# Two gated cross-attention layers: the products beside the attention units in another order

**Profiler page.** The page is one execution under the profiler, slowest core; times in us unless marked ns, Lnnn a source line. Parts: engine busy times, 40 slices in busy tenths (PEclk is TensorE's granted clock), DMA queues, the critical chain, the costliest instruction groups (busy, mean ns, idle before and its releaser), DMA issues.

```text
span 1052.4 us, 18637 instructions
## 1 busy us (share of the span) xinstructions
PE 1008.4 (96%) x7262; PEld 557.7 (53%) x7262; DVE 642.4 (61%) x1109; ACT 652.8 (62%) x739; POOL 644.6 (61%) x348
## 2 busy tenths in 40 slices
PE   9999999999999998999999999999899999988887
PEld 4555444444554554555655556555555555555553
DVE  6989949754225554655655565556555565567767
ACT  5786534422124685766768666667776666777764
POOL 4477778333000677866668866667975576878771
PEclk9999999999999998999999999999999999999999
DMA  9887664752312999999999999999999999999995
GB/s 337 253 305 223 185 216 130 174 97 53 91 60 68 185 210 222 209 210 189 200 195 184 225 211 202 199 208 172 217 210 209 195 202 172 167 208 195 181 197 160
DMA packets 521179, 198.04 MB, mean 188 GB/s; under 512 B 485876, under 2 KB 503988, under 8 KB 521092
## 3 DMA queue, kind: packets, MB, share of 16 engines
q1 hardware_dynamic: 521092, 196.86, 90.2%
HBM read 59.24 MB, written 13.63 MB: 69 GB/s over the span
## 4 chain that ended last, share of the span: by engine, by line
PE 76%; DMA 6%; POOL 5%; DVE 4%; SPq 4%; issue 3%; ACT 2%; DVEq 0%; ACTq 0%; POOLq 0%
PE ps L602 35%; PE ps L859 11%; PE ps L818 10%; PE ps L882 9%; PE ps L884 5%; PE ps L838 2%; POOL region_y L1825 2%; DMA region_q<-region_q 2%; SPq L556 2%; DVE p_max L1660 1%; DMA region_o<-region_y 1%; SPq L550 1%; PE ps L624 1%; DMA ln_t<-stage 1%; POOL region_w L1825 1%
## 5 line engine op out<-in xcount | busy, mean ns | idle before, releaser
L1825 POOL TENSOR_TENSOR region_y<-p,region_b 128x1536 f16<-128x1536 f32 x128 | 397.2, 3103 | 264.2 <-ACT region_b L1055 225.6
L1326 ACT ACTIVATE p<-ps,p_max 128x1536 f32<-128x1536 f32 x128 | 197.1, 1540 | 166.5 <-DVE p_max L1660 166.3
L1660 DVE TENSOR_REDUCE p_max<-ps 128x1 f32<-128x1536 f32 x128 | 224.7, 1755 | 74.4 <-PE ps L838 50.2
L882 PE MATMUL ps<-region_q,region_c 128*128 128x192 f16 x1536 | 212.2, 249 | 4.0 <-DMA region_o<-region_y 2.9
L1055 ACT ACTIVATE region_b<-p 128x1536 f16<-128x1536 f32 x128 | 189.7, 1482 | 27.4 <-DMA region_c<-region_b 19.1
L884 PE MATMUL ps<-region_q,region_o 128*128 128x96 f16 x1536 | 206.6, 208 | 0.0
L859 PE MATMUL ps<-region_q,region_c 128*128 128x512 f16 x768 | 187.0, 380 | 0.0
L882 PEld LDWEIGHTS ps<-region_q,region_c 128*128 128x128 f16 x1536 | 152.5, 99 | 26.8 <-issue 12.0
L602 PE MATMUL ps<-region_w,region_q 128*128 128x512 f16 x576 | 141.8, 393 | 22.5 <-DMA region_q<-region_q 15.8
L884 PEld LDWEIGHTS ps<-region_q,region_o 128*128 128x128 f16 x1536 | 152.2, 99 | 12.4 <-issue 0.8
L818 PE MATMUL ps<-ln_t,region_w 128*128 128x512 f16 x576 | 131.5, 379 | 0.0
(11 more groups left out here) (163 smaller groups left out, 1209.0 us busy)
## 6 DMA issues: line engine op xcount, KB each, us to landing
stage<-ctx_in SPq DMA_DIRECT2D x16, 512.0 KB, 4.5
stage<-ctx_t_in SPq DMA_DIRECT2D x15, 512.0 KB, 8.7
stage<-wq_in SPq DMA_DIRECT2D x16, 384.0 KB, 4.2
stage<-wo_in SPq DMA_DIRECT2D x16, 384.0 KB, 4.1
k_scratch<-region_o SPq DMA_DIRECT2D x12, 384.0 KB, 5.8
region_q<-k_scratch SPq DMA_DIRECT2D x8, 576.0 KB, 5.4
region_q<-v_scratch SPq DMA_DIRECT2D x8, 576.0 KB, 4.5
x_res<-x_in SPq DMA_DIRECT2D x8, 512.0 KB, 8.7
```

The costliest lines, as they stand in the source:

```text
L882: nc.tensor.matmul(bank(6, VW), pt_hi[:, m % PT, i, :], v_head[:, b, i, :], start=i == 0, stop=False, skip_group_check=True)
L1326: nc.scalar.activation(p32[:, m % 2, :], rows, ACT.Exp, bias=p_max[:, m % 4:m % 4 + 1], accum_out=den[:, m % 4:m % 4 + 1]).then_inc(e32_ok, 1)
L1660: nc.vector.reduce_max(p_max[:, m % 4:m % 4 + 1], rows, axis=AX, negate=True).then_inc(max_ok, 1)
L1825: return nc.gpsimd.tensor_tensor(out, a, b, op)
```

**Timings so far.**

| | before |
|---|---|
| device time, median | 1056.58 us |
| profiled execution | 1054.23 us, span 1052.4 us |
| mean granted TensorE clock | 0.987 |
| TensorE busy | 1008.4 us (96%) |
| VectorE / ScalarE / GpSimd busy | 61% / 62% / 61% |
| attention units | about 350 to 1020 us of the span |

**Computes.**

```python
x = x + jnp.tanh(g_xattn[0]) * _L0_xattn_ref(_layernorm(x, axis=-1), ctx_4096, ...)
x = x + jnp.tanh(g_ffn[0]) * _L0_ffn_ref(_layernorm(x, axis=-1), ...)
x = x + jnp.tanh(g_xattn[1]) * _L1_xattn_ref(_layernorm(x, axis=-1), ctx_4096, ...)
x = x + jnp.tanh(g_ffn[1]) * _L1_ffn_ref(_layernorm(x, axis=-1), ...)
...
def _L1_xattn_ref(latents, context, Wq, Wk, Wv, Wo):
    H, KV, HD = (16, 4, 96)
    hidden = jnp.concatenate([context, latents], axis=1)
    q = (latents @ Wq.T).reshape(b, q_len, H, HD)
    k = (hidden @ Wk.T).reshape(b, s_len, KV, HD)
    v = (hidden @ Wv.T).reshape(b, s_len, KV, HD)
    ...
    scores = jnp.einsum('bkgqd,bksd->bkgqs', q, k) * scale
    attn = jax.nn.softmax(scores.astype(jnp.float32), axis=-1).astype(q.dtype)
    out = jnp.einsum('bkgqs,bksd->bkgqd', attn, v)
    ...
    return out @ Wo.T
```

**Change tried.** Only the order is changed; every product is still made. In the tables the key is the unit in its stage. The units without side work were 0 and 12, and are 0 and 4 (in the last stage, where the tables of the fourth layer also fill units, the output products stand in other units). The products 0 to 3 move from units 11, 13, 14 and 15 to 12 to 15, in plain order, so wo_place is dropped. The second and third query product move to units 8 to 11. The weights' splits and loads move one unit ahead, the key loads begin at unit 0 and wait for the scores of the stage before and not for its value products. TensorE waits for one more count (wo_free, 60) before one product after the loop.

```diff
@@ -276,14 +276,14 @@
 
 
 
-        Q_AT = {1: (0, 0), 2: (0, 1), 5: (1, 0), 6: (1, 1), 9: (2, 0), 10: (2, 1)}
-        Q_AT_FIRST = {2: (0, 0), 3: (0, 1), 5: (1, 0), 6: (1, 1), 7: (2, 0), 9: (2, 1)}
+        Q_AT = {1: (0, 0), 2: (0, 1), 8: (1, 0), 9: (1, 1), 10: (2, 0), 11: (2, 1)}
+        Q_AT_FIRST = {2: (0, 0), 3: (0, 1), 5: (1, 0), 7: (1, 1), 9: (2, 0), 11: (2, 1)}
         V_AT = {0: 2, 1: 3}
-        WO_AT = {3: 4, 4: 5, 7: 6, 8: 7, 11: 0, 13: 2, 14: 1, 15: 3}
-        WO_AT_LAST = {1: 4, 2: 5, 5: 6, 6: 7, 9: 0, 10: 1, 13: 2, 14: 3}
-        WO_SPLIT, WQ_SPLIT = {8: 0, 9: 1, 10: 2, 11: 3}, {12: 0, 13: 1, 14: 2, 15: 3}
-        WQ_LOAD, WO_LOAD = {9: 0, 10: 1, 11: 2, 12: 3}, {3: 0, 4: 1, 5: 2, 6: 3}
-        KV_LOAD = {1: 0, 2: 1, 7: 2, 8: 3, 13: 4}
+        WO_AT = {3: 4, 5: 5, 6: 6, 7: 7, 12: 0, 13: 1, 14: 2, 15: 3}
+        WO_AT_LAST = {2: 4, 3: 5, 5: 6, 6: 7, 10: 0, 11: 1, 14: 2, 15: 3}
+        WO_SPLIT, WQ_SPLIT = {7: 0, 8: 1, 9: 2, 10: 3}, {12: 0, 13: 1, 14: 2, 15: 3}
+        WQ_LOAD, WO_LOAD = {8: 0, 9: 1, 10: 2, 12: 3}, {3: 0, 4: 1, 5: 2, 6: 3}
+        KV_LOAD = {0: 0, 1: 1, 2: 2, 7: 3, 13: 4}
         LAST = NU - UPS
         STATS4 = {-2: 0, 0: 1, 3: 2, 7: 3, 11: 4, 15: 5}
         NORM4 = {-1: 0, 1: 1, 4: 2, 8: 3, 12: 4}
@@ -293,7 +293,7 @@
         CHOOSE_REST = {4: 0, 6: 1, 9: 2, 13: 3}
         TURN_W = {5: 0, 8: 1, 10: 2, 14: 3}
         SCALE_X = {5: 0, 8: 1, 10: 2, 14: 3}
-        MIX = {7: (0, 0), 8: (0, 1), 11: (1, 0), 12: (1, 1), 15: (2, 0)}
+        MIX = {7: (0, 0), 8: (0, 1), 9: (1, 0), 12: (1, 1), 13: (2, 0)}
         STORE = {9: 0, 13: 1}
 
         def wo_n(g):
@@ -322,9 +322,6 @@
             if w is None or (w >= 4 and t == 0):
                 return None
             return 8 * (t - 1 if w >= 4 else t) + w
-
-        def wo_place(w):
-            return w + {1: 1, 2: -1}.get(w % 8, 0) if w < 8 * (TS - 1) else w
 
         def o_at(m):
             return (m - 7) // 4 if m >= 7 and m % 4 == 3 else None
@@ -524,7 +521,7 @@
 
             def turn_o(k):
                 if k >= 2:
-                    sp.wait_ge(wo_ready, max(wo_place(2 * k - 4), wo_place(2 * k - 3)) + 1)
+                    sp.wait_ge(wo_ready, 2 * k - 2)
                 sp.wait_ge(o_lo_ok, k + 1)
                 sp.dma_start_transpose(o_t[:, k % 2, :, :, :].rearrange("p h j q -> p (h j) q"),
                                        o_cast[:, :, :].rearrange("p h n -> p (h n)")).then_inc(o_ld[k % 2], 16)
@@ -563,7 +560,7 @@
                 piece = KV_LOAD.get(u)
                 if piece is not None and t < TS - 1:
                     if piece == 0 and t > 0:
-                        sp.wait_ge(pv_ok, UPS * t)
+                        sp.wait_ge(sc_ready, UPS * t)
                     if piece < 3:
                         load_k(t + 1, piece)
                     elif piece == 3:
@@ -986,6 +983,7 @@
             pe.wait_ge(o_ok, NU - 4)
             turn_last(0, 30, (0, 1, 2))
             pe.wait_ge(fin_ok, 5)
+            pe.wait_ge(wo_free, 60)
             expert_mix(7, 2, 1)
             weigh(NU - 3)
             pe.wait_ge(lt_lo, 1)
@@ -1650,7 +1648,7 @@
             def add_out(at, w):
                 i = TPB * (w // 8 % B) + w % 8 // 2
                 xh = x_tile(i, (w % 2) * 512, 512)
-                dve.wait_ge(wo_ready, wo_place(w) + 1)
+                dve.wait_ge(wo_ready, w + 1)
                 nc.vector.scalar_tensor_tensor(xh, bank(at), tg[:, 1:2], xh, ALU.mult, ALU.add
                                                ).then_inc(wo_free, 1)
 
@@ -1677,7 +1675,7 @@
                                                ALU.mult, ALU.add).then_inc(o_ok, 1)
 
             def expert_stats(i):
-                dve.wait_ge(wo_free, wo_place(8 * (TS - 2) + 2 * i + 1) + 1)
+                dve.wait_ge(wo_free, 8 * (TS - 2) + 2 * i + 2)
                 stats(i, LN4)
 
             def logits(at, i):
```

**Outcome.** Change in run time: -0.38%.

The changed kernel takes 1052.58 us (median of 8 runs, 1050.36 to 1054.34) against 1056.15 us of the kernel before in the same comparison (8 runs). The ratio is 0.9962, 95% interval 0.9944 to 0.9981: faster, but by 0.4%, where 1.7% was forecast (1039 against 1056.6 us). The time lies outside the range of the prediction.

What follows compares the result with a forecast made beforehand. TensorE was taken to set the attention loop's pace; its waits of 15.8 and 5.4 us, together 21.2 us, would go, less 4 us taken off, so 1056.6 less about 17 gave 1039 us, range 1033 to 1050.

Steps and rivals of the forecast that it cites:

- TensorE sets the pace of the attention loop: Attention loop: TensorE is busy without a break outside its waits, so only its waiting, 21.2 us, can go.
- 15.8 us for the turned output: Products with the output weights wait 15.8 us, 7 times, for the turned attention output; three units' distance removes this.
- 5.4 us for the split weights' low halves: TensorE's wait for the weights' low halves on GpSimd, 5.4 us, 3 times; split one unit earlier, used one later, it goes.
- The one of the seven waits that the prediction could not place: One of the seven waits for the turned output, not placed at a moved product; part of the reason for taking off 4 us.
- I took off 4 us: Deduction from 21.2 us: one unplaced wait, and last-stage waits for turned probabilities that two empty units in a row may bring.
- the one microsecond that I had named and not counted: First stage, granted clock 0.94: a smoother stream may win a microsecond there, left out of the sum.
- The sentence on the other side: Turns fill the DMA queues; TensorE meets them later, 3 us in each of 8 stages, ending at 1059 us; slower 0.03.
- one unit more of room: Last stage: its first output products get one unit more before use, an empty one of 3.44 us.

**Why the prediction was wrong.**

The kernel was forecast to fall from 1056.6 to 1039 us; it fell to 1052.6 us, from 1056.2 us in the same comparison. Faster was right, the forecast gain was more than four times the measured one.

- **What bounds the loop.** The prediction said that TensorE sets the pace of the attention loop and that its waits can simply be taken out. This is the step that failed. It holds only without the loads: with the loads of weights, keys and values cut to small pieces (the results are then wrong, every instruction and DMA stays), every stage from the second to the seventh took 81.0 us without a single wait, and the kernel 1037.1 us. In the real kernel a second chain, the transposing DMAs of the probabilities behind SyncE's queue, is in part of each stage slower than TensorE: over units 3 to 5 of the stages with output-weight loads, two turns and the load took 5.15 us of the queue a unit on average, against TensorE's 81.0 / 16 = 5.06 us, and 4.58 us with small loads. TensorE's old waits had hidden it.
- **The waits that were to go.** The prediction counted 15.8 us for the turned output and 5.4 us for the split weights' low halves as gone. They went: neither has a row left among TensorE's waits after the change. Three units of distance instead of two was enough. The one of the seven waits that the prediction could not place was at a moved product like the others: five stood at unit 13 of other stages, two at units 1 and 13 of the last one, and all seven products moved one unit later.
- **What was taken off for waits that come back.** I took off 4 us, for one wait that I could not place and for the last stage. In the first seven stages (a stage is 16 units) 16.4 us of these waits were removed and the sum of TensorE's waits fell only from 19.3 to 15.6 us: 12.7 us came back under other names, 11.0 us of the new sum for the turned low halves, where there had been 1.9 us. Less time at half clock (a granted clock of 0.50 for 10.2 instead of 20.4 us) gave back up to half of the difference, about 5 us, against the one microsecond that I had named and not counted. Together the seven stages gained 7.3 us.
- **The main cause** of the missing gain is thus the DMA traffic beside the turns, and for the loop it is shown: cutting the loads alone, with every instruction kept, made the changed kernel 15.5 us faster, from 1052.6 to 1037.1 us; cutting only the output weights' loads made it 3.3 us faster. Of its 15.6 us of waits in the first seven stages 6.1 us were left with all loads small, all of them in the first stage, where most loads had stayed whole; for the waits there the cause is open. Nor is it known what small loads would have given the old order, and whether the longer issues in SyncE's queue or the later landings weigh more. The sentence on the other side had this mechanism, turns in full DMA queues that TensorE meets later, but as the unlikely case, and at 3 us in each stage. It came, as waits of 1 to 3 us a stage in stages 2 to 5, most of them about the fifth unit. Two other explanations were tried and fell: the key loads put back to their old units (1053.4 us), and the second empty unit moved from 4 to 9 (1053.6 us), left the time within about 1 us of where it was.
- **The last stage.** The prediction counted its moved products as a gain, with one unit more of room. The stage, to the kernel's end, grew from 123.9 to 130.3 us. With its tables alone put back it took 126.0 us and the kernel 1049.0 us, so the new tables cost 3.6 us in the medians. This stage is not bound by TensorE alone, which waited 15.6 us in it before the change; its side work filled time in which the softmax and the fourth layer's chain go on, and moving it made TensorE wait 3.8 us for a turned tile and 2.6 us for an exponential, with 6.8 us at half clock about the end of each of the two. With only the first two products put back the stage still took 128.9 us, which does not stand out from the 128.7 to 130.3 us of five kernels with all the new tables, so the larger part lies in the moves from unit 9 on: four output products one unit later, two mixing products two units earlier. Which of them it is was not tried. Nor do the profiles settle at which unit the time goes: the wait of 2.6 us was followed by half clock in the changed kernel and by none in another with the same tables, whose stage still took 129.2 us. The 2.1 us between 126.0 us and the stage before the change are open too; the clock was at half for 15.0 us of the one and 7.9 us of the other, and TensorE enters the stage nearer to its softmax chain, but no run separates these.
- **What I could have seen.** The page before showed DMA at nine tenths or more through the loop, and the first stage's DMA share was 1.03. A sum of removed waits needs, beside it, the pace of the next chain in the same stretch: in that trace SyncE's queue already took 452.99 - 447.92 = 5.07 us for two turns and a weight load in stage 1, and 5.26 us on average over units 3 to 5 of stages 1, 3 and 5.

The first of these two figures is read from these rows of the kernel before (SyncE's queue in order of time, start us, us):

```profile
447.92 1.45 SPq L550 DMA_TRANSPOSE region_c<-region_b  x1
449.42 2.76 SPq L556 DMA_TRANSPOSE region_o<-region_y  x1
452.24 0.66 SPq L343 DMA_DIRECT2D stage<-wo_in  x1
452.99 2.09 SPq L550 DMA_TRANSPOSE region_c<-region_b  x1
```

The Trainium skill, "DMA: Bandwidth & Descriptors", section "Issuing engines are not separate DMA queues", says that all DMAs run on the same 16 DMA engines and interleave. The trace agrees as far as it goes: turns of high halves landed after 4.7 us beside full loads and after 3.9 us beside small ones in the new order (4.3 us beside full loads in the old one), all issued from SyncE.

**What to carry to other kernels.**

Before a wait of the busiest engine is booked as a gain, work out the pace of the next chain in the same stretch, the DMA queue's included: here 5.15 us a unit in the stretches with loads stood behind 5.06 us, and 12.7 of 16.4 us came back under another name. To find what a pipeline would do without contention, keep every DMA and its semaphore and cut only its bytes; that one run, 15.5 us faster, told more than two changes of order that left the time where it was. Run the kernel before that way too, which was not done here. Treat a first or last stage apart: side work that fills gaps there may be worth more where it stands than the wait that it suffers; here the last stage waited 3.8 us for turned outputs with the old tables and was 4.3 us shorter than with the new ones.

**What the hardware showed that was not expected.**

- The issue of a low half's transposing DMA in units 3 to 6 of stages 1, 3 and 5 held SyncE's queue for 2.5 us on average beside full loads (1.8 to 3.3 us) and for 1.8 us beside small ones (1.4 to 3.1 us), so loads slow not only the landing of the turns but the queue behind them.
- The DMA share hardly tells whether the turns keep up: it was 1.10 from 420 to 904 us with 8.8 us of TensorE idle, and 1.03 with none.
- TensorE's granted clock fell to 0.50 in the last stage around waits of 3.8 and 2.6 us, for 6.8 us each time. Waits of 0.2 to 1.4 us in stages 2, 4 and 5 of the changed kernel left it at 1.00; in stage 3, where one of 1.8 us ended at 608.4 us, it was at half for 3.4 us. The length of the wait alone does not decide it: one of 1.9 us in the same kernel, ended at 420.2 us, left the clock at 1.00, and so did one of 2.5 us in the last stage of the kernel with small loads of output weights.
